# A decoder layer on eight cores: cross-attention stacks of 97 rows with zeros between in place of 49, and other step lists

**Profiler page.** How to read it: one execution, slowest core, us unless ns; L and a number is a source line. 1 busy time by engine, 2 the same in 40 slices (tenths; PEclk the granted TensorE clock), 3 DMA queues, 4 the chain that set the end, 5 groups by cost and what they waited for, 6 DMA issues and landing times.

```text
span 272.0 us, 3999 instructions; the slowest of 8 cores (265.9 to 272.0 us)
## 1 busy us (share of the span) xinstructions
PE 248.8 (91%) x1346; PEld 163.4 (60%) x1346; DVE 163.2 (60%) x540; ACT 121.6 (45%) x198; POOL 106.6 (39%) x90
## 2 busy tenths in 40 slices
PE   6729999899798899999999999999989998999992
PEld 6619678347577436647433335443459887898881
DVE  4626783658676989784698889035247542622115
ACT  1511334662433613563445467667946244453210
POOL 8001875382677000478200015380555354724003
PEclk9995999999999999999999999999999999999999
DMA  5874175988963577273274061525243626220004
GB/s 123 217 138 151 38 212 130 264 212 175 240 144 82 163 101 116 44 145 69 77 156 45 6 104 15 155 43 116 80 98 56 154 81 132 99 80 0 2 0 154
DMA packets 26100, 30.03 MB, mean 110 GB/s; under 512 B 3544, under 2 KB 15448, under 8 KB 26072
## 3 DMA queue, kind: packets, MB, share of 16 engines
q1 hardware_dynamic: 26080, 29.78, 47.6%
HBM read 23.71 MB, written 5.87 MB: 109 GB/s over the span
## 4 chain that ended last, share of the span: by engine, by line
PE 65%; DMA 12%; DVE 7%; SPq 5%; issue 4%; ACT 3%; POOL 3%; ACTq 0%; DVEq 0%
PE proj L884 14%; PE score L989 10%; PE up L1047 8%; PE down L1063 7%; PE score L992 7%; PE max L961 6%; DMA stage<-in_w 4%; PE heads_ps L1014 4%; PE sums_ps L1014 3%; DMA self_q_stack<-self_shift_rows 3%; DMA self_bo<-in_self_bo 3%; DVE max L781 2%; DMA self_q_stack<-self_q_rows 2%; DVE cross_row_max L781 1%; PE max L989 1%
## 5 line engine op out<-in xcount | busy, mean ns | idle before, releaser
L781 DVE CUSTOM_DVE_ANT_0 max<-max,mask_q 128x256 f32<-128x256 f32 x128 | 50.8, 452 | 4.7 <-issue 2.6
L631 ACT ACTIVATE probs<-score,padc_f 128x512 f32<-128x512 f32 x56 | 38.1, 687 | 25.7 <-PE score L992 21.8
L854 DVE CAST hid<-h 128x256 fp32r<-128x256 f16 (+1 forms) x28 | 17.9, 652 | 31.0 <-ACT h L658 21.0
L1047 PE MATMUL up<-xf,w0r 128*128 128x256 f32 (+1 forms) x224 | 32.9, 300 | 2.3 <-ACT h L658 1.9
L961 PE MATMUL max<-cross_k_blocks,q 128*128 128x512 f32 x64 | 31.3, 511 | 2.5 <-DVE cross_row_max L781 2.0
L1047 PEld LDWEIGHTS up<-xf,w0r 128*128 128x128 f32 x224 | 30.0, 190 | 5.7 <-issue 2.6
L1063 PE MATMUL down<-w1r,hid 128*128 128x512 f32 x128 | 31.2, 392 | 0.0
L526 POOL TENSOR_TENSOR w0r<-stage,w0r 128x1024 fp32r<-128x1024 f32 x8 | 19.2, 2408 | 22.8 <-ACT w0r L577 22.8
L989 PE MATMUL score<-cross_q_stack,cross_k_stack 49*128 49x512 f32 x56 | 27.9, 499 | 0.0
L884 PE MATMUL proj<-xt,wq 128*128 128x256 f32 x192 | 26.8, 305 | 0.0
L526 POOL TENSOR_TENSOR w1r<-stage,w1r 128x1024 fp32r<-128x1024 f32 x8 | 19.1, 2399 | 19.6 <-ACT w1r L577 19.6
(11 more groups left out here) (140 smaller groups left out, 378.4 us busy)
## 6 DMA issues: line engine op xcount, KB each, us to landing
stage<-in_w SPq DMA_DIRECT2D x16, 512.0 KB, 5.1
self_q_stack<-self_q_rows SPq DMA_DIRECT2D x12, 256.0 KB, 6.3
cross_q_stack<-cross_q_rows SPq DMA_DIRECT2D x12, 256.0 KB, 6.2
self_q_rows<-q SPq DMA_DIRECT2D x8, 256.0 KB, 3.2
cross_q_rows<-q SPq DMA_DIRECT2D x8, 256.0 KB, 3.6
x_keep<-in_x SPq DMA_DIRECT2D x4, 256.0 KB, 5.6
probs<-in_self_wq SPq DMA_DIRECT2D x2, 512.0 KB, 9.5
stage<-in_ctx_t SPq DMA_DIRECT2D x2, 512.0 KB, 7.7
```

The source lines that it names most:

```text
L631: act.activation(probs[:, place, u % 4, :], score_bank(A, m, u)[1][:, :], ACT.Exp, bias=pad, scale=A.scale).then_inc(A.exp_done, 1)
L781: mx = dve.tensor_tensor_reduce(one, one, mask_q[m][:, qt, :], 1.0, -FLOOR, ALU.add, ALU.max, A.row_max[:, qt, blk + j, c:c + 1])
L854: dve.tensor_copy(hid[:, n % RING, cols], h16[:, n % 2, cols]).then_inc(hid_ready, 1)
L1047: mm = pe.matmul(up_ps[n % 2][:, t0 * P:t1 * P], w0r[f // 4 % 3][h][:, k, f % 4 * P:(f % 4 + 1) * P], xf[:, k, t0 * P:t1 * P], start=(k == ...
```

**Timings so far.**

| what | value |
|---|---|
| time, median of three runs | 271.09 us (270.14 to 272.46) |
| the profiled execution, its own time | 273.75 us |
| its span, on the slowest core | 272.0 us |
| spans of the eight cores | 265.9 to 272.0 us |
| busy: TensorE | 248.8 us, 91% |
| busy: VectorE | 163.2 us, 60% |
| busy: ScalarE | 121.6 us, 45% |
| busy: GpSimd | 106.6 us, 39% |
| chain that ended last: TensorE | 65% |
| of it, the score matmul and its mask | 10% and 7% |
| of it, DMA | 12% |

**Computes.**

```python
# x, ctx: (16, 256, 512); the layer norm comes before each part
# self: 16 heads of 32, one key head
scores = einsum('bqhd,bkd->bhqk', q, k) / sqrt(32)          # causal mask, softmax
# cross: 32 heads of 16 in 8 groups of 4, one key head for each group
scores = einsum('bgrqd,bgkd->bgrqk', q, k) / sqrt(16)       # mask (256, 256) and padding, softmax
x = x + out @ Wo.T + bo
x = x + gelu(layernorm(x).astype(f16) @ W0.T + b0).astype(f16) @ W1.T + b1
```

**Patch.** Both the query and the key stack of the cross attention get 97 rows, as in the self attention: 48 rows as before, rows 48 to 95 of zeros, and the shift (the ones) in row 96. The key stacks, which GpSimd filled with ones, are filled with zeros, and then their row 96 with ones. GpSimd clears each half of the cross query stack (a new step, clear_stack) once the self scores that lay there are done, and the loads of the stack wait for that. All five step lists are in another order; GpSimd's is shown whole, of the others the first lines.

```diff
--- before.py
+++ after.py
@@ -29,6 +29,8 @@
 SHIFT_MAX = 1e29
 FLOOR = 3e38
 EPS = 1e-5
+SHIFT_ROW = 96
+CROSS_STACK = 97
 
 
 
@@ -52,7 +54,7 @@
         self.causal = causal
         self.KB = 1 if causal else self.NB
         self.VD = head_dim * self.KB
-        self.shift_row, self.stack = 3 * head_dim, 3 * head_dim + 1
+        self.stack = SHIFT_ROW + 1 if causal else CROSS_STACK
         self.scale = float(head_dim) ** -0.5
 
 
@@ -87,72 +89,74 @@
 SYNC_ORDER = """
-load_x 0, load_chunk 0-2, load_biases C, load_biases S, load_x 1, load_chunk 3-4, stack_k S0, load_pad 0, spill_q S0, load_chunk 5,
-spill_shift S0.0, stack_q S0.0, stack_shift S0.0, spill_shift S0.1, stack_q S0.1, stack_shift S0.1, load_chunk 6, load_pad 1, stack_k S1,
...
+load_chunk 0-1, load_x 0, load_biases C, load_chunk 2, load_biases S, load_x 1, load_chunk 3, load_pad 0, load_chunk 4, stack_k S0,
+spill_q S0, load_chunk 5, load_pad 1, spill_shift S0.0, stack_q S0.0, stack_shift S0.0, spill_shift S0.1, stack_q S0.1, stack_shift S0.1,
...
 """
 POOL_ORDER = """
-set_ones 0, root S0, root S1, split_low 3, bias_residual S0.0-1, bias_residual S1.0, set_ones 1, split_low 4, bias_residual S1.1,
-split_low 5, query_mask 0-1, split_low 6-9, root C0, k_spread C0, bias_residual C0.0-1, split_low 10, root C1, split_low 11,
-bias_residual C1.0-1, k_spread C1, head_low C0.0, split_low 12, head_low C0.1, split_low 13-15, ffn_root 0.0.1, split_low 16-18,
-ffn_root 1.0, split_low 19-21, ffn_root 1.1, split_low 22-27
+set_ones 0-1, root S0, bias_residual S0.0, root S1, split_low 3, bias_residual S0.1, bias_residual S1.0-1, query_mask 0-1, split_low 4-9,
+root C0, bias_residual C0.0, k_spread C0, clear_stack 0-1, bias_residual C0.1, split_low 10, root C1, k_spread C1, bias_residual C1.0,
+split_low 11, bias_residual C1.1, head_low C0.0, split_low 12-13, head_low C0.1, split_low 14-15, ffn_root 0.0.1, split_low 16-22,
+ffn_root 1.0-1, split_low 23-27
 """
 SCALAR_ORDER = """
-turned_high S1.0-1, k_high S1, split_high 4, shift_copy S0.0, v_bias S1, shift_copy S0.1, split_high 5, q_high S1.0-1, exponential S0.0-5,
-shift_copy S1.0, split_high 6, exponential S0.6-9, split_high 7, exponential S0.10-11, head_high S0.0-1, split_high 8-9, k_high C0,
...
+turned_high S1.0-1, k_high S1, shift_copy S0.0, v_bias S1, split_high 4-5, shift_copy S0.1, q_high S1.0-1, exponential S0.0-5,
+split_high 6, exponential S0.6-9, k_high C0, head_high S0.0, exponential S0.10-11, split_high 7-8, head_high S0.1, shift_copy S1.0,
...
 """
 VECTOR_ORDER = """
-norm_stats S0, norm_apply S0, turned_low S0.0-1, split_low 0-1, set_idents, split_low 2, k_low S0, set_masks, v_for_use S0, k_spread S0,
-norm_stats S1, norm_apply S1, q_low S0.0, max_scan S0.0-1, q_low S0.1, max_scan S0.2-4, turned_low S1.0-1, max_scan S0.5-7, shifts S0.0,
...
+norm_stats S0, norm_apply S0, turned_low S0.0, set_idents, split_low 0, turned_low S0.1, set_masks, split_low 1-2, k_low S0, k_spread S0,
+v_for_use S0, norm_stats S1, norm_apply S1, q_low S0.0, max_scan S0.0-1, q_low S0.1, max_scan S0.2-4, turned_low S1.0-1, max_scan S0.5-6,
...
 """
 TENSOR_ORDER = """
-turn S0.0-1, k_project S0, v_project S0, v_turn S0, q_project S0.0-1, max_unit S0.0-3, turn S1.0-1, max_unit S0.4-6, k_project S1,
-max_unit S0.7-8, v_project S1, shift_turn S0.0, max_unit S0.9-10, v_turn S1, max_unit S0.11, q_project S1.0, shift_turn S0.1,
...
+turn S0.0-1, k_project S0, v_project S0, v_turn S0, q_project S0.0-1, max_unit S0.0-1, turn S1.0, max_unit S0.2-4, turn S1.1,
+max_unit S0.5-6, k_project S1, max_unit S0.7-8, v_project S1, shift_turn S0.0, max_unit S0.9-10, v_turn S1, max_unit S0.11, q_project S1.0,
...
 """
@@ -241,7 +245,7 @@
             SELF.mask_k0 = sb(early, "self_mask_k0", [P, NT, S], BF16)
             SELF.k_stack = [sb(early, f"self_k_stack{m}", [SELF.stack, SELF.KB, S], F32R) for m in range(B)]
         turned = sb(es, "turned", [P, 2 * 512 + 16], F32)
-        k_stack1 = sb(es, "cross_k_stack1", [P // 2, CROSS.KB, S], F32R)
+        k_stack1 = sb(es, "cross_k_stack1", [CROSS.stack, CROSS.KB, S], F32R)
         bias1 = SELF.bo
 
 
@@ -262,7 +266,7 @@
 
         with ExitStack() as early:
             x_norm = sb(early, "x_norm", [P, NT, D], F32)
-            CROSS.k_stack = [sb(early, "cross_k_stack0", [P // 2, CROSS.KB, S], F32R), k_stack1]
+            CROSS.k_stack = [sb(early, "cross_k_stack0", [CROSS.stack, CROSS.KB, S], F32R), k_stack1]
         xn16 = sb(es, "xn16", [P, TT, D], F16)
         xf = sb(es, "xf", [P, DC, TOK], F32R)
 
@@ -434,7 +438,7 @@
                     if m:
                         sp.wait_ge(A.score_ready, A.NU * (m - 1) + 4 * A.groups_of_tile[t])
                     else:
-                        sp.wait_ge(SELF.score_ready, SELF.NU * (t + 1))
+                        sp.wait_ge(stack_cleared, t + 1)
                 for part, row in ((0, 0), (1, 1), (0, 2)):
                     sp.dma_start(A.q_stack[m][row * A.HD:(row + 1) * A.HD, t, :, :].rearrange("d (g c) q -> d g (c q)", c=DC).bitcast(F32),
                                  A.q_rows[m, part, t].rearrange("(g d) c q -> d g (c q)", d=A.HD)).then_inc(A.q_stacked[m][t], 16)
@@ -463,8 +467,8 @@
                     if m:
                         sp.wait_ge(A.score_ready, A.NU * (m - 1) + 4 * A.groups_of_tile[t])
                     else:
-                        sp.wait_ge(SELF.score_ready, SELF.NU * (t + 1))
-                sp.dma_start(A.q_stack[m][A.shift_row:A.stack, t, :, :].bitcast(F32), A.shift_rows[m, t:t + 1]).then_inc(A.shift_stacked[m][t], 16)
+                        sp.wait_ge(stack_cleared, t + 1)
+                sp.dma_start(A.q_stack[m][SHIFT_ROW:SHIFT_ROW + 1, t, :, :].bitcast(F32), A.shift_rows[m, t:t + 1]).then_inc(A.shift_stacked[m][t], 16)
 
             do = dict(load_x=load_x, load_chunk=load_chunk, load_biases=load_biases, load_ffn_biases=load_ffn_biases, load_pad=load_pad, spill_q=spill_q, stack_q=stack_q, spill_k=spill_k, stack_k=stack_k, spill_shift=spill_shift, stack_shift=stack_shift)
             for step, args in steps(SYNC_ORDER, SELF, CROSS):
@@ -502,7 +506,15 @@
             pool.memset(minus_half[:, :], -0.5).then_inc(halves_set, 1)
 
             def set_ones(m):
-                pool.memset(CROSS.k_stack[m][:, :, :].bitcast(F32), 1.0).then_inc(stacks_set, 1)
+                pool.memset(CROSS.k_stack[m][:, :, :].bitcast(F32), 0.0).then_inc(keys_cleared, 1)
+                pool.wait_ge(keys_cleared, m + 1)
+                pool.memset(CROSS.k_stack[m][SHIFT_ROW:SHIFT_ROW + 1, :, :].bitcast(F32), 1.0).then_inc(stacks_set, 1)
+                pool.wait_ge(stacks_set, m + 1)
+
+            def clear_stack(t):
+
+                pool.wait_ge(SELF.score_ready, SELF.NU * (t + 1))
+                pool.memset(CROSS.q_stack[0][:, t, :, :].bitcast(F32), 0.0).then_inc(stack_cleared, 1)
 
             def root(A, m):
                 pool.wait_ge(halves_set, 1)
@@ -672,7 +684,7 @@
             for m in range(B):
                 dve.memset(SELF.v_use[m][:, :, :, :], 0.0).then_inc(consts_set, 1)
                 dve.memset(CROSS.v_use[m][:, :, :, :], 1.0).then_inc(consts_set, 1)
-                dve.memset(SELF.k_stack[m][SELF.shift_row:SELF.stack, :, :].bitcast(F32), 1.0).then_inc(consts_set, 1)
+                dve.memset(SELF.k_stack[m][SHIFT_ROW:SELF.stack, :, :].bitcast(F32), 1.0).then_inc(consts_set, 1)
             dve.memset(ones_v[:, :, :], 1.0).then_inc(consts_set, 1)
 
             def set_idents():
```

More of the change, by code:

```diff
@@ L89 @@
 SYNC_ORDER = """
-load_x 0, load_chunk 0-2, load_biases C, load_biases S, load_x 1, load_chunk 3-4, stack_k S0, load_pad 0, spill_q S0, load_chunk 5,
-spill_shift S0.0, stack_q S0.0, stack_shift S0.0, spill_shift S0.1, stack_q S0.1, stack_shift S0.1, load_chunk 6, load_pad 1, stack_k S1,
-load_chunk 7, spill_shift S1.0, spill_q S1, load_chunk 8-9, stack_q S1.0, stack_shift S1.0, stack_q S1.1, spill_k C0, load_ffn_biases,
-load_chunk 10, stack_k C0, spill_shift S1.1, load_chunk 11, stack_shift S1.1, spill_q C0, stack_q C0.0, spill_shift C0.0, stack_shift C0.0,
@@ L94 @@
-stack_q C0.1, spill_k C1, load_chunk 12-13, stack_k C1, spill_shift C0.1, stack_shift C0.1, spill_q C1, stack_q C1.0, spill_shift C1.0,
-stack_shift C1.0, stack_q C1.1, load_chunk 14-15, spill_shift C1.1, stack_shift C1.1, load_chunk 16-27
+load_chunk 0-1, load_x 0, load_biases C, load_chunk 2, load_biases S, load_x 1, load_chunk 3, load_pad 0, load_chunk 4, stack_k S0,
+spill_q S0, load_chunk 5, load_pad 1, spill_shift S0.0, stack_q S0.0, stack_shift S0.0, spill_shift S0.1, stack_q S0.1, stack_shift S0.1,
@@ new lines @@
+load_chunk 6-7, spill_q S1, load_chunk 8, stack_q S1.0, load_chunk 9, spill_shift S1.0, stack_k S1, stack_shift S1.0, spill_k C0,
+load_chunk 10-11, spill_shift S1.1, load_ffn_biases, stack_q S1.1, stack_k C0, stack_shift S1.1, spill_q C0, stack_q C0.0,
+spill_shift C0.0, stack_shift C0.0, spill_k C1, stack_q C0.1, stack_k C1, spill_shift C0.1, load_chunk 12, stack_shift C0.1, spill_q C1,
```

(79 more changed lines are left out.)

**Effect.** The kernel now needs 3.5% less time.

The kernel took 262.6 us in place of 271.8 us (medians of four executions each, the range before 270.14 to 275.59): ratio 0.965, 95% interval 0.959 to 0.972, so 7.7 to 11.2 us less. Some executions are slower than the rest, as the one of these four in which the cores of one die had a granted clock of 0.80 to 0.85, against 0.98 on the other (290.52 us; the others took 260.99 to 263.95, median 261.2), and the ratios of this document leave them out, while its medians don't. The profiled execution took 260.99 us, its span is 259.2 us, and the spans of the eight cores run from 255.0 to 259.2 us.

What follows compares the result with a forecast made beforehand. TensorE was taken as the limit in the cross attention, busy 20.00 of 20 us. The sum 271.1 - 18 + 5 + 1 = 259 became 258.5 us with new lists, range 252.5 to 265.5.

Steps and rivals of the forecast that it cites:

- 64 x 0.28 = 18 us of TensorE's own time: Cross attention: each of 64 score and mask pairs on a core loses about 0.28 us excess, 18 us of TensorE time.
- the self pair's time: Self attention, 97 rows: one score product and its mask product take 0.47 us, against 0.75 us in the cross attention.
- I give back 5 us: Part of the 18 us not reaching the end: little slack on VectorE, ScalarE and later feed-forward weight loads; 5 us.
- the later weights: Weights of the feed-forward part, loading behind the last maxima, with less slack left; part of the 5 us given back.
- 1 us for both: GpSimd: memsets before the first normalisation's root (some 5.4 us more, mostly hidden) and query stack clears (3.6 us per half); 1 us charged.
- The rest of the step lists I count as zero: Step lists, apart from the new GpSimd memsets and clears: counted as 0 us in the sum.
- with new lists fitted to shorter pairs I say 258.5 us: Whole kernel: the sum of 259 us, set to 258.5 us for new lists fitted to shorter score and mask pairs.
- The way to the other side: Cross attention excess hangs on operand types and loads, so nothing bought; memsets and clears delay: 275 us; chance of slower 0.03.

**Why the prediction was right, and where its sizes were off.**

The prediction was 258.5 us, range 252.5 to 265.5; the kernel took 262.6 us, 9.2 us less than before where 12.6 were forecast. The main cause of the gain is the row count of the cross score products. A product over 49 rows between products over 128 cost 0.28 us more than one over 97, and with stacks of 97 rows that excess vanished: score to score went from 0.75 to 0.46 us. It was shown by one row: with stacks of 64 rows and everything else as in the changed kernel the pair took 0.75 us and the kernel 1.016 times the time of before, with 65 rows 0.46 us and 0.964 times.

What makes the border between 64 and 65 rows (0.75 against 0.46 us) no run here shows, nor what products over 49 or 64 rows cost among themselves, since each has a product over 128 rows for a neighbour.

Point by point:

- "64 x 0.28 = 18 us of TensorE's own time": right for the step, too large as a sum. That the cross pair would come down to the self pair's time with its 97 rows was the author's estimate from the earlier trace rows, and the runs showed it. Where scores follow each other with only the mask between, each step after the first gave the whole 0.28 us (0.75 to 0.46). But seven of the 64 scores come right behind products with the values, and from 64 to 65 rows the seven steps that end there gave 0.2 us in all in place of 2.0.
- "I give back 5 us": right in kind and near in size. From stacks of 64 rows to stacks of 65 the stretch from the first to the last cross score shrank by 11.9 us and not by 18, so 6 us didn't arrive. Up to 2 of them are the steps behind the values, which the prediction hadn't named. VectorE's share, which it had named, was shown: where a max unit stands between two scores, TensorE now steps at 0.77 us, the time of VectorE's two scans, and not at the 0.70 us that the quickest tenth of these steps took, and it waits 0.9 us for VectorE's last shifts. With half of each scan left out the step fell to 0.71 us, the wait to nothing, the stretch by 1.8 us and the median span by 2.7 us; the same edit with the slow 64-row products won nothing in the trace (269.5 to 269.6 us). What is left, some 2 us, for which the prediction named ScalarE and the later weights, wasn't tried and stays open.
- "1 us for both" the memsets and the clears: right to what can be seen. With the 97 rows, their memsets and clears and the lists of before, the first cross score came at 101.6 us, against 103.0 us before. In the changed kernel the first tile came 5.7 us later, but with the first load and the first root put back to where they were the first cross score came only 0.5 us earlier.
- "The rest of the step lists I count as zero", and then "with new lists fitted to shorter pairs I say 258.5 us" where the sum was 259: this is the step that was off. The lists bought nothing on top of the rows, they cost. With the 97 rows and the old lists the kernel took 0.957 (0.947 to 0.968) of the time before, with the new lists 0.965 (0.959 to 0.972); these times of the slowest core leave it open, but the median core took 254.5 us with the old lists and 258.1 us with the new ones. That is about as much as the 3.4 us between forecast and result. Without the lists the sum was 12 us of gain, and the median core with the old lists took 11.7 us less than before (254.5 against 266.2 us in the same measurement). Such closeness is in part luck: the 5 us given back were named for VectorE, ScalarE and the weights, while up to 2 of the 6 us that didn't arrive were something else; and how much the clock at the start adds, no run separates.
- The way to the other side, that the excess hangs on operand types and loads and not on rows, is refuted by the 64 and 65 rows, which have the same types and loads.

**What to carry to other kernels.**

Read the distance between starts, not the length of a matmul, and compare the same pair of products at two heights: here the product over 49 rows was 0.50 us long and its pair took 0.75 us, the one over 97 rows was 0.58 us long and its pair took 0.46 us. Work that multiplies less cost more. Where a trace shows such a gap between a low product that alternates with products over 128 rows (here 49 and 64 rows) and a higher one (here 65 and 97), padding the low one with zeros is worth a run, if the memsets lie off the path; the row count alone moved this kernel by 5% (1.016 of the time before with 64 rows, 0.964 with 65). Then ask which engine's period lies next below the new one, here VectorE's 0.77 us a unit against 0.70, and count the gain only down to it. And read the spans of all cores beside the slowest one: the slowest left open what the new step lists cost, and the median core showed it.

**What was not expected of the hardware.**

A memset on GpSimd took as long for one partition as for 97: 1.80 us for 1x2048 and for 97x2048 values (1.86 us from start to start), and 3.51 us for 97x4096. Filling a single row of ones (1.80 us) cost as much as clearing the whole key stack (1.80 us).

With the late start TensorE's clock took another course, and by the windows that hid a part of it. The windows of core 0 before (busy time of TensorE, its weight loads, VectorE, ScalarE, GpSimd, then the granted clock, DMA share and GB/s):

```profile
14.00:18.00 4.00, 1.00 (x9) 0.67 (x7) 0.39 (x1) 0.00 (x0) 0.00 (x0) 1.00 0.62 99
18.00:22.00 4.00, 2.83 (x16) 2.79 (x17) 3.16 (x11) 0.82 (x2) 0.00 (x0) 0.74 0.96 295
22.00:26.00 4.00, 4.00 (x30) 4.00 (x30) 2.61 (x8) 1.78 (x3) 0.96 (x3) 0.83 0.27 85
```

And of the same core after:

```profile
10.00:14.00 4.00, 0.30 (x2) 0.30 (x3) 1.26 (x6) 0.00 (x0) 2.83 (x4) 0.51 0.95 213
14.00:18.00 4.00, 4.00 (x25) 4.00 (x24) 2.62 (x7) 3.15 (x5) 1.47 (x1) 0.64 0.94 207
18.00:22.00 4.00, 3.12 (x26) 2.62 (x25) 3.97 (x8) 1.39 (x3) 0.33 (x1) 1.00 0.65 146
22.00:26.00 4.00, 4.00 (x34) 4.00 (x35) 2.73 (x11) 0.89 (x3) 0.95 (x2) 1.00 0.30 93
```

Before, TensorE worked early, then waited (busy 1.00 of 4 us) for ScalarE, which waited 5.8 us for the load of the biases, and the granted clock was 0.50 from 20 to 23 us, during the query projection that followed (0.74 and 0.83 as means of the windows). After, it waited first (busy 0.30 of 4 us), the clock of 0.50 fell between 11 and 16 us, on the wait and on earlier work, and the query projection, from 21.9 us on, ran at 1.00. The median of the eight cores for the 48 products of that projection went from 7.5 to 6.0 us, and the first self max unit came 1.4 us later for a start that was 5.7 us later. So the quicker projection makes up 1.5 of the 4.3 us that were hidden.

That isn't the best course, though. With the 97 rows and the lists of before TensorE started at 10.0 us, the granted clock between 14 and 18 us was 1.00 on all eight cores (0.50 to 0.64 in the changed kernel), the projection took 6.0 us as well, and the first self max unit came at 24.2 us in place of 28.3. Of these 4 us 3.7 are the earlier start (10.0 in place of 13.7 us); what the clock adds no run tested by itself.
